# QKV stage: bv added by TensorE, v split out of PSUM, x3 formed by VectorE, v rows stored from ScalarE's queue

## The chip, the cores and the metric

The kernel runs on one core of a Trainium2 chip. The metric is the time of one execution on the device, in microseconds (us); the figure given is the median of several runs. Beside the runs there is one execution under the hardware profiler, and all rows shown come from it. The engines are TensorE (PE; PEld is its weight load), VectorE (DVE), ScalarE (ACT), GpSimd (POOL) and SyncE (SP), which here only issues transfers.

## The reference, cut to what matters

The program is a chain of four layers on B = 8 batches of S = 512 tokens with D = 256 channels, in float32. The change lies in the first part of the third layer, a transformer block whose input is the output of a mixture of experts with two experts a token:

```python
x = _ln(src) * (1.0 + scale) + shift          # src: what the expert layer returns
q = (x @ Wq + bq).reshape(B, S, 16, 16).transpose(0, 2, 1, 3)
k = (x @ Wk + bk).reshape(B, S, 16, 16).transpose(0, 2, 1, 3)
v = (x @ Wv + bv).reshape(B, S, 16, 16).transpose(0, 2, 1, 3)
...
x = x + (ctx @ Wo + bo)                       # ctx: attention's output
```

The stage forms x from the expert rows, and from it q, k, v and the sum x + bo, which the kernel calls x3 and which a later stage takes up as the residual. Matrix products are made of float32 numbers split in two parts, high and low, of a type that TensorE multiplies at one pass: each product is high x high + high x low + low x high.

## The kernel before, in words

Stages follow one another with a barrier between them: routing, experts, QKV (`stage_qkv`, lines 1292 to 1633), attention, feed-forward. Only `stage_qkv` changes. It loops over the 8 batches. A batch is four tiles of 128 tokens (TT = 4) by two halves of 128 channels (DC = 2). Each engine runs its own list of instructions in the order in which the code writes them, and semaphores join the lists. The lists overlap the batches: while q and k of batch b are worked on, batch b + 1 is summed and normalised.

- VectorE, per turn b of the loop: `mix(b + 1)` forms the gated sum of the two gathered expert rows (lines 1557 and 1567, four instructions each) and its statistics; `split_qk` takes the low halves of q and k of batch b (line 1594), two before and two after `normalise(b + 1)`, which writes z (line 1582); `split_x(b + 1)` takes the low half of the modulated x (line 1589); `add_bv(b)` adds bv to v out of PSUM (line 1603).
- TensorE: `queries_keys(b)` (line 1453, 24 matmuls), `x_back(b - 1)` transposes x back to rows of tokens (line 1472), `transposes(b + 1)` turns z (line 1442), `values(b)` forms v (line 1463, 24 matmuls). Values and x_back write the same two banks of PSUM, `row_bank`.
- ScalarE: `queries_keys(b)` takes q and k out of PSUM, whole and high half (lines 1507 and 1511); `x3_out(b - 1)` copies x_back's result out of PSUM (line 1519); `modulate(b + 1)` applies scale and shift to z (line 1496); `v_out(b)` casts v to its high half (line 1526).
- GpSimd: `root` raises the variance to the power -1/2 (line 1406); `gather` issues indirect transfers for batch b + 3 (line 1401); `add_bo` adds bo to x3 (line 1415); `v_low` takes the low half of v (line 1411).
- SP issues all plain transfers of the stage, in order: eight stores of q and k (line 1357), the store of x3 of the batch before (line 1367), the load of x three batches ahead (line 1348), the store of v (line 1362). At the end it waits until all stores have landed.

v's low and high halves stand in one tile, `v_parts`, in rows of 33 numbers a head and token tile: 16 high, a one, 16 low.

Of the kernel before, what the change touches and what calls it, by code (L numbers as in the profile page):

```python
# [7 lines left out]
ALU = mybir.AluOpType  # L8
# [1283 lines left out]
def stage_qkv(nc, w, k):  # L1292
# [4 lines left out]
    with ExitStack() as ctx:  # L1297
# [14 lines left out]
        v = m.sb("v", [P, TT, D])  # L1312
# [17 lines left out]
        v_ps, v_added = m.sem("v_ps"), m.sem("v_added")  # L1330
        v_high, v_split = m.sem("v_high"), m.sem("v_split")
        x3_ps, x3_sb, x3_ready = m.sem("x3_ps"), m.sem("x3_sb"), m.sem("x3_ready")
# [4 lines left out]
        def v_views(h):  # L1337

            by_token = lambda ap: ap.rearrange("p h t d -> p t h d")
            return (by_token(v_parts[h][:, :, :, 0:HD]), by_token(v_parts[h][:, :, :, HD + 1:VW]),  # L1340
                    v[:].rearrange("p t (h d) -> p t h d", d=HD))

        with nc.Block() as block:  # L1343

            @block.sync
            def _(eng):
                def load(b):
                    eng.dma_start(x[b % 2][:], tokens(k["y0"][b])).then_inc(x_loaded[b % 2], 16)
# [11 lines left out]
                def store_v(b):  # L1360
                    eng.wait_ge(v_split, b + 1)
                    eng.dma_start(k["v_rows"][b * H:(b + 1) * H].rearrange("h p n -> p h n"),
                                  v_parts[b % 2][:].bitcast(F32).rearrange("p h t n -> p h (t n)")).then_inc(v_stored[b % 2], 16)

                def store_x3(b):
                    eng.wait_ge(x3_ready, b + 1)
                    eng.dma_start(tokens(k["x3"][b]), x3[b % 2][:]).then_inc(x3_stored[b % 2], 16)

                for b in two:
                    load(b)  # L1370
                eng.wait_ge(z_ready, 1)
                load(2)

                for j, (tile, loaded) in enumerate(zip(k["first_bias"], k["first_bias_loaded"])):
                    eng.dma_start(tile[:], head_bias(w, j)).then_inc(loaded, 16)
                eng.dma_start(k["first_mask"][:], k["mask"][:, 0]).then_inc(k["first_mask_loaded"], 16)
                for b in range(B):
                    store_qk(b)
                    if b > 0:
                        store_x3(b - 1)  # L1380
                    if b + 3 < B:
                        eng.wait_ge(z_ready, b + 2)
                        load(b + 3)
                    store_v(b)
                store_x3(B - 1)
                for h in two:
                    eng.wait_ge(qk_stored[h], 16 * 8 * (PAIRS + 1))
                    eng.wait_ge(v_stored[h], 16 * (PAIRS + 1))
                    eng.wait_ge(x3_stored[h], 16 * (PAIRS + 1))

            @block.gpsimd
            def _(eng):
# [15 lines left out]
                def v_low(b):  # L1408
                    eng.wait_ge(v_high, b + 1)
                    hi, lo, whole = v_views(b % 2)  # L1410
                    eng.tensor_tensor(lo, whole, hi.bitcast(F32), ALU.subtract).then_inc(v_split, 1)

                def add_bo(b):
                    eng.wait_ge(x3_sb, b + 2)
                    eng.tensor_tensor(x3[b % 2][:], x3[b % 2][:], k["bo"][:].unsqueeze(1).to_broadcast([P, TT, D]), ALU.add
                                      ).then_inc(x3_ready, 1)

                half = TT // 2
# [5 lines left out]
                for b in range(B):  # L1424
                    if b + 1 < B:
                        root(b + 1)
                    if b + 3 < B:
                        gather(b + 3, range(half))
                    if b > 0:
                        add_bo(b - 1)  # L1430
                    if b + 3 < B:
                        gather(b + 3, range(half, TT))
                    v_low(b)
                add_bo(B - 1)

            @block.tensor
            def _(eng):
# [18 lines left out]

                def values(b):
                    eng.wait_ge(x3_sb, b + 1)
                    for t in range(TT):
                        rows = slice(t * P, (t + 1) * P)  # L1460
                        for c in range(DC):
                            for q, (wt, xt) in enumerate(pairs):
                                last = eng.matmul(row_bank[t // 2][:, t % 2 * D:(t % 2 + 1) * D], xt[b % 2][:, c, rows],
                                                  wt[2][:, c, :], start=(c == 0 and q == 0), stop=(c == DC - 1 and q == 2))
                    last.then_inc(v_ps, 1)

                def x_back(b):
                    eng.wait_ge(v_added, b + 1)
# [7 lines left out]
                eng.sem_inc(x3_sb, 1)  # L1476
                transposes(0)
# [10 lines left out]
            def _(eng):  # L1488
# [26 lines left out]
                def x3_out(b):  # L1515
                    eng.wait_ge(x3_stored[b % 2], 16 * (b // 2 + 1))
                    eng.wait_ge(x3_ps, b + 1)
                    for j in two:
                        last = eng.copy(x3[b % 2][:, j * TT // 2:(j + 1) * TT // 2, :].rearrange("p t d -> p (t d)"), row_bank[j][:])
                    last.then_inc(x3_sb, 1)  # L1520

                def v_out(b):
                    eng.wait_ge(v_stored[b % 2], 16 * (b // 2 + 1))
                    eng.wait_ge(v_added, b + 1)
                    hi, _, whole = v_views(b % 2)
                    eng.copy(hi, whole).then_inc(v_high, 1)

                eng.sem_inc(qk_split, 4)
                for h in two:
                    eng.sem_inc(qk_stored[h], 16 * 8)  # L1530
                    eng.sem_inc(v_stored[h], 16)
                    eng.sem_inc(x3_stored[h], 16)
# [3 lines left out]
                for b in range(B):  # L1536
                    queries_keys(b)
                    if b > 0:
                        x3_out(b - 1)
# [3 lines left out]
                x3_out(B - 1)  # L1543

            @block.vector
            def _(eng):
                def mix(b):
                    step = Chain(eng, dve, 5 if b == 0 else 8 + 2 * TT + 3 * (b - 1) - 2)
# [48 lines left out]
                def add_bv(b):  # L1597
                    if b > 0:
                        eng.wait_ge(v_split, b)
                    eng.wait_ge(v_ps, b + 1)  # L1600
                    for j in two:
                        rows = slice(j * TT // 2, (j + 1) * TT // 2)
                        last = eng.tensor_tensor(v[:, rows, :], row_bank[j][:].rearrange("p (t d) -> p t d", d=D),
                                                 k["bv"][:].unsqueeze(1).to_broadcast([P, TT // 2, D]), ALU.add)
                    last.then_inc(v_added, 1)

                step = Chain(eng, dve)
                step(eng.memset(ones[:], 1.0))
# [4 lines left out]
                step(last)  # L1613
                eng.sem_inc(set_once, 1)
# [7 lines left out]
                for b in range(B):  # L1622
                    if b + 1 < B:
                        mix(b + 1)
                    for n in two:
                        split_qk(b, n)
# [6 lines left out]
                    add_bv(b)  # L1633
# [786 lines left out]
```

## Time and profile before

| | us |
|---|---|
| median of 3 runs | 1813.19 (1808.64 to 1814.11) |
| the profiled execution | 1812.52 |
| its span, first to last instruction | 1810.8 |
| the stretch 686 to 881 us, the changed stage | 195 |
| the stretch 881 to 1550 us, attention | 669 |

The rows below come from four views. The busy time by stretches has, for each stretch: start and end in us from the span's start, its length, then the busy us of PE, PEld, DVE, ACT and POOL with the number of instructions in brackets, the mean granted clock of TensorE as a share of full speed, the mean busy share of the 16 DMA engines, and GB/s. A timeline has a line for each run of like instructions: start in us, duration in us from the first start to the last end, engine, line of the code, operation, output<-inputs, shapes, count; in square brackets how long the engine had been idle before it and what ended that wait. The duration of one instruction overlaps the next one's start a little. For SP's queue the duration is that of the issue, not of the transfer. The list of DMA issues gives the time from issue to landing.

### The profile page before, as it was taken

The numbers are of one execution on the slowest core, as the hardware profiler recorded it, in microseconds if no ns is written. First come the engines' busy times: TensorE is split into PE (matmuls) and PEld (weight loads), VectorE is DVE, ScalarE is ACT, GpSimd is POOL, SyncE is SP. The second block draws the span as 40 slices with busy tenths as digits, with TensorE's granted clock in tenths as the row PEclk, the third lists the DMA queues.
The fourth block names the chain that finished last, engine by engine and source line by source line (L and its number), as shares of the span: only waits on it lengthen the run. The fifth ranks groups of instructions, "written<-read, shape, count | busy, mean of one in ns | idle before, by whom it ended". The sixth has DMA issues, their size and how long they took to land. (4 is left out here: it accounts for less than half of the span.)

```text
span 1810.8 us, 38056 instructions
## 1 busy us (share of the span) xinstructions
PE 1583.0 (87%) x10427; PEld 1293.1 (71%) x10427; DVE 1463.3 (81%) x3314; ACT 1283.2 (71%) x2419; POOL 898.5 (50%) x652
## 2 busy tenths in 40 slices
PE   5674299999999993676499999999999999599998
PEld 3342299999999992665377777777777777488887
DVE  3776588888888884886499999999999999456765
ACT  2586366666667662565499999999999999454553
POOL 2267400000000005773599988989989999123443
PEclk9786599999999996887799999999999999799999
DMA  2635667677776654787798888888888888111210
GB/s 64 215 134 181 243 226 240 228 226 227 235 235 227 222 178 170 242 260 234 238 280 264 260 275 254 270 266 269 264 261 275 259 257 259 54 30 41 70 39 32
DMA packets 216499, 371.30 MB, mean 205 GB/s; under 512 B 46981, under 2 KB 148294, under 8 KB 199558
## 3 DMA queue, kind: packets, MB, share of 16 engines
q1 hardware_dynamic: 210054, 353.85, 61.8%
q0 software_dynamic: 6400, 16.92, 2.7%
q8 instruction: 20, 0.33, 0.1%
q14 instruction: 25, 0.20, 0.0%
HBM read 301.71 MB, written 68.98 MB: 205 GB/s over the span
## 5 line engine op out<-in xcount | busy, mean ns | idle before, releaser
L1894 ACT ACTIVATE att_probs<-att_negated,att_neg_max 128x512 f32<-128x512 f32 x512 | 373.0, 729 | 21.7 <-DVE att_neg_max L1941 21.7
L1950 DVE TENSOR_TENSOR att_pT_lo<-att_pT_bank,att_pT_hi 128x512 fp32r<-128x512 f32 x512 | 351.2, 686 | 0.4 <-ACT att_pT_hi L1902 0.3
L1401 POOL DMA_INDIRECT qkv_e_row<-scratch_e_rows,kept_row_i x64 | 65.4, 1022 | 502.6 <-POOLq L1108 484.6
L1848 PE MATMUL att_pT_bank<-kept_ident,att_probs 128*128 128x128 f32 x2048 | 307.4, 273 | 0.0
L1902 ACT CAST att_pT_hi<-att_pT_bank 128x512 fp32r<-128x512 f32 x512 | 296.0, 578 | 5.5 <-PE att_pT_bank L1848 0.2
L1848 PEld LDWEIGHTS att_pT_bank<-kept_ident,att_probs 128*128 128x128 f32 x2048 | 255.3, 140 | 43.9 <-issue 0.7
L1839 PE MATMUL att_score_bank<-att_qk 128*128 128x512 f32 x512 | 241.4, 472 | 21.9 <-DMA att_qk<-scratch_qk_rows 19.8
L1860 PE MATMUL att_mix_bank<-att_pT_hi,att_v 128*33 128x512 f32 x512 | 222.1, 434 | 1.1 <-ACT att_mixed L1908 1.1
L1860 PE MATMUL att_mix_bank<-att_pT_lo,att_v 128*33 128x512 f32 x512 | 201.6, 394 | 0.0
L1202 PE MATMUL moe_down_bank<-moe_w_hi,moe_hid_hi 128*128 128x256 f32 x624 | 179.9, 288 | 0.9 <-DVE moe_hid_lo L1267 0.7
L1941 DVE CUSTOM_DVE_ANT_0 att_negated<-att_score_bank,attention_ahead_bias 128x512 f32<-128x512 f32 x256 | 175.3, 685 | 6.3 <-PE att_score_bank L1839 1.9
L1188 PE MATMUL moe_up_bank<-moe_xT_hi,moe_w_hi 128*128 128x256 f32 x624 | 177.5, 284 | 2.8 <-DVE moe_xT_lo L1248 2.8
L1941 DVE CUSTOM_DVE_ANT_0 att_negated<-att_score_bank,att_bias 128x512 f32<-128x512 f32 x256 | 175.3, 685 | 5.2 <-POOL att_bias L1786 0.9
L1188 PE MATMUL moe_up_bank<-moe_xT_lo,moe_w_hi 128*128 128x256 f32 x624 | 177.2, 284 | 0.0
L1188 PE MATMUL moe_up_bank<-moe_xT_hi,moe_w_lo 128*128 128x256 f32 x624 | 177.2, 284 | 0.0
L1202 PE MATMUL moe_down_bank<-moe_w_hi,moe_hid_lo 128*128 128x256 f32 x624 | 176.5, 283 | 0.0
L1202 PE MATMUL moe_down_bank<-moe_w_lo,moe_hid_hi 128*128 128x256 f32 x624 | 176.5, 283 | 0.0
L1786 POOL TENSOR_TENSOR attention_ahead_bias<-attention_ahead_bias,attention_ahead_mask 128x2048 f32<-128x2048 f32 x32 | 131.1, 4117 | 16.3 <-POOLq L1343 11.2
L1839 PEld LDWEIGHTS att_score_bank<-att_qk 128*128 128x128 f32 x512 | 96.8, 189 | 53.5 <-DMA att_qk<-scratch_qk_rows 20.1
L1786 POOL TENSOR_TENSOR att_bias<-att_bias,attention_ahead_mask 128x2048 f32<-128x2048 f32 x32 | 131.9, 4122 | 2.2 <-DMA att_bias<-in_fside_Bx16xSxS_dram 2.2
L1786 POOL TENSOR_TENSOR attention_ahead_bias<-attention_ahead_bias,att_mask 128x2048 f32<-128x2048 f32 x32 | 131.1, 4119 | 3.6 <-issue 2.4
L1786 POOL TENSOR_TENSOR att_bias<-att_bias,att_mask 128x2048 f32<-128x2048 f32 x32 | 131.9, 4121 | 0.0
(356 smaller groups left out, 4164.5 us busy)
## 6 DMA issues: line engine op xcount, KB each, us to landing
attention_ahead_bias<-in_fside_Bx16xSxS_dram SPq DMA_DIRECT2D x64, 1024.0 KB, 5.5
att_bias<-in_fside_Bx16xSxS_dram SPq DMA_DIRECT2D x64, 1024.0 KB, 5.5
moe_w<-in_L_cond_exp_w_dram SPq DMA_DIRECT2D x58, 1024.0 KB, 7.1
att_qk<-scratch_qk_rows SPq DMA_DIRECT2D x384, 64.0 KB, 5.0
moe_ahead_w<-in_L_cond_exp_w_dram SPq DMA_DIRECT2D x20, 1024.0 KB, 5.8
scratch_e_rows<-moe_out SPq DMA_DIRECT2D x39, 256.0 KB, 2.1
scratch_v_rows<-qkv_v_parts SPq DMA_DIRECT2D x8, 1056.0 KB, 11.0
att_v<-scratch_v_rows SPq DMA_DIRECT2D x128, 66.0 KB, 4.4
```

Of the source, the lines that this page charges most:

```text
L1188: last = eng.matmul(up_bank[f // 2][:, (f % 2) * SLOTS:(f % 2 + 1) * SLOTS], lhsT, rhs, start=(q == 0), stop=(q == len(pairs) - 1))
L1202: last = eng.matmul(down_bank[:, t * D:(t + 1) * D], lhsT, rhs[h][:, f, :], start=(f == 0 and q == 0), stop=(f == FC - 1 and q == 2))
L1401: eng.indirect_dma_start(e_row[b % 2][j][:, t, :], None, k["e_rows"], bass.IndirectOffsetOnAxis(k["row_i"][:, at:at + 1], 0)).then_inc(don ...
L1786: eng.tensor_tensor(flat, flat, mask[half][:].rearrange("p t s -> p (t s)"), ALU.add).then_inc(bias_masked, 1)
L1839: eng.matmul(bank, qk[j][:, 0, t * P:(t + 1) * P].bitcast(F32R), qk[j][:, 1, :].bitcast(F32R), start=True, stop=True).then_inc(scores_ps, 1)
L1848: last = eng.transpose(pT_bank[s % 4][:, c * P:(c + 1) * P], probs[s % 4][:, c * P:(c + 1) * P], k["ident"][:])
L1860: last = eng.matmul(mix_bank[0:VW, :], v[j][:, c, :].bitcast(F32R), pT[:, c, :], start=(c == 0 and n == 0), stop=(c == TT - 1 and n == 1))
L1894: eng.activation(probs[s % 4][:], negated[s % 4][:], ACT.Exp, bias=neg_max[s % 4][:], scale=-1.0).then_inc(probs_ready, 1)
L1902: eng.copy(pT_hi[j][:, :, t * P:(t + 1) * P], pT_bank[s % 4][:].rearrange("p (c q) -> p c q", q=P)).then_inc(pT_high, 1)
L1941: eng.tensor_tensor_reduce(negated[s % 4][:], score_bank[s % 2][:], bias[j][:, t, :], -1.0, BIG, ALU.add, ALU.min, neg_max[s % 4][:]).then ...
L1950: eng.tensor_tensor(pT_lo[j % 2][:, :, cols], pT_bank[s % 4][:].rearrange("p (c q) -> p c q", q=P), pT_hi[j][:, :, cols].bitcast(F32), ALU ...
```

## The change

TensorE adds bv to v itself: after the six matmuls of a token tile come two more, whose weights are a matrix with ones in its first row and zeros elsewhere, and whose moving operands are the high and low halves of bv. ScalarE then takes v's high half straight from the two PSUM banks, one copy a bank, and VectorE the low half, one subtraction a bank (`split_v`); the tile `v` and GpSimd's `v_low` are gone. x3 with bo is taken from PSUM by VectorE in two additions (`x3_out`, now between the first and the second q/k subtraction), in place of ScalarE's copy and GpSimd's `add_bo`. The store of v moves from SP's queue to ScalarE's, for batch b - 1 after the q/k activations of batch b and for the last batch at the end. GpSimd keeps the power and the gathers.

```diff
-        v = m.sb("v", [P, TT, D])
+        first_row = m.sb("first_row", [P, P], F32R)
+        bv_parts = [m.sb(f"bv_{part}", [P, D], F32R) for part in ("hi", "lo")]
...
-            return (by_token(v_parts[h][:, :, :, 0:HD]), by_token(v_parts[h][:, :, :, HD + 1:VW]),
-                    v[:].rearrange("p t (h d) -> p t h d", d=HD))
+            return by_token(v_parts[h][:, :, :, 0:HD]), by_token(v_parts[h][:, :, :, HD + 1:VW])
+
+        def in_bank(j):
+            return row_bank[j][:].rearrange("p (t h d) -> p t h d", h=H, d=HD)
...
                 def store_x3(b):
-                    eng.wait_ge(x3_ready, b + 1)
+                    eng.wait_ge(x3_sb, b + 2)
                     eng.dma_start(tokens(k["x3"][b]), x3[b % 2][:]).then_inc(x3_stored[b % 2], 16)
...
-                    store_v(b)
...
                         root(b + 1)
                     if b + 3 < B:
-                        gather(b + 3, range(half))
-                    if b > 0:
-                        add_bo(b - 1)
-                    if b + 3 < B:
-                        gather(b + 3, range(half, TT))
-                    v_low(b)
-                add_bo(B - 1)
+                        gather(b + 3, range(TT))
...
+                def add_bv(t):
+
+                    for n, part in enumerate(bv_parts):
+                        last = eng.matmul(row_bank[t // 2][:, t % 2 * D:(t % 2 + 1) * D], first_row[:], part[:], start=False,
+                                          stop=(n == 1))
+                    return last
+
                 def values(b):
                     eng.wait_ge(x3_sb, b + 1)
                     for t in range(TT):
@@ -1461,11 +1448,12 @@
                         for c in range(DC):
                             for q, (wt, xt) in enumerate(pairs):
                                 last = eng.matmul(row_bank[t // 2][:, t % 2 * D:(t % 2 + 1) * D], xt[b % 2][:, c, rows],
-                                                  wt[2][:, c, :], start=(c == 0 and q == 0), stop=(c == DC - 1 and q == 2))
+                                                  wt[2][:, c, :], start=(c == 0 and q == 0), stop=False)
+                        last = add_bv(t)
...
-                    eng.wait_ge(v_added, b + 1)
+                    eng.wait_ge(v_split, b + 1)
...
+                eng.wait_ge(set_once, 1)
                 transposes(0)
...
+                def store_v(b):
+                    eng.wait_ge(v_split, b + 1)
+                    eng.dma_start(k["v_rows"][b * H:(b + 1) * H].rearrange("h p n -> p h n"),
+                                  v_parts[b % 2][:].bitcast(F32).rearrange("p h t n -> p h (t n)")).then_inc(v_stored[b % 2], 16)
 
                 def v_out(b):
                     eng.wait_ge(v_stored[b % 2], 16 * (b // 2 + 1))
-                    eng.wait_ge(v_added, b + 1)
-                    hi, _, whole = v_views(b % 2)
-                    eng.copy(hi, whole).then_inc(v_high, 1)
+                    eng.wait_ge(v_ps, b + 1)
+                    hi, _ = v_views(b % 2)
+                    for j in two:
+                        eng.copy(hi[:, j * TT // 2:(j + 1) * TT // 2], in_bank(j)).then_inc(v_high, 1)
...
                 for b in range(B):
                     queries_keys(b)
                     if b > 0:
-                        x3_out(b - 1)
+                        store_v(b - 1)
                     if b + 1 < B:
                         modulate(b + 1)
                     v_out(b)
-                x3_out(B - 1)
+                    if b == B - 1:
+                        store_v(b)
...
+                def x3_out(b):
+                    eng.wait_ge(x3_stored[b % 2], 16 * (b // 2 + 1))
+                    eng.wait_ge(x3_ps, b + 1)
+                    for j in two:
+                        last = eng.tensor_tensor(x3[b % 2][:, j * TT // 2:(j + 1) * TT // 2, :],
+                                                 row_bank[j][:].rearrange("p (t d) -> p t d", d=D),
+                                                 k["bo"][:].unsqueeze(1).to_broadcast([P, TT // 2, D]), ALU.add)
+                    last.then_inc(x3_sb, 1)
+
+                def split_v(b):
+                    hi, lo = v_views(b % 2)
                     for j in two:
...
+                        eng.wait_ge(v_high, 2 * b + j + 1)
+                        last = eng.tensor_tensor(lo[:, rows], in_bank(j), hi[:, rows].bitcast(F32), ALU.subtract)
+                    last.then_inc(v_split, 1)
+
+                for h in two:
+                    eng.sem_inc(x3_stored[h], 16)
                 step = Chain(eng, dve)
+                eng.memset(z[:, 0, 0:P], 0.0)
+                eng.memset(z[0:1, 1, 0:P], 1.0)
...
+                step(eng.tensor_copy(first_row[:], z[:, 0, 0:P]))
+                eng.tensor_copy(first_row[0:1, :], z[0:1, 1, 0:P])
+                step(eng.tensor_copy(bv_parts[0][:], k["bv"][:]))
+                step(eng.tensor_tensor(bv_parts[1][:], k["bv"][:], bv_parts[0][:].bitcast(F32), ALU.subtract))
                 eng.sem_inc(set_once, 1)
...
                 for b in range(B):
                     if b + 1 < B:
                         mix(b + 1)
-                    for n in two:
-                        split_qk(b, n)
+                    split_qk(b, 0)
+                    if b > 0:
+                        x3_out(b - 1)
+                    split_qk(b, 1)
                     if b + 1 < B:
                         normalise(b + 1)
                     for n in two:
                         split_qk(b, DC + n)
                     if b + 1 < B:
                         split_x(b + 1)
-                    add_bv(b)
+                    split_v(b)
+                x3_out(B - 1)
```

## Rows read from the trace of the kernel before

**Rows 1.** Busy time by stretches, stretch of the changed stage (columns above)

```profile
686.00:881.00 195.00, 103.33 (x512) 90.25 (x512) 125.19 (x242) 89.64 (x122) 113.71 (x89) 0.75 0.74 232
```

**Rows 2.** Timeline of VectorE, one steady batch (columns above)

```profile
740.38 1.39 DVE L1582 TENSOR_SCALAR qkv_z<-qkv_x,qkv_mv,qkv_rstd 128x256 f32<-128x256 f32 x4 [0.34 <-POOL qkv_rstd L1406]
...
745.32 3.95 DVE L1589 TENSOR_TENSOR qkv_xT_lo<-qkv_xT,qkv_xT_hi 128x512 fp32r<-128x512 f32 x2 [2.35 <-ACT qkv_xT_hi L1496]
749.20 1.27 DVE L1603 TENSOR_TENSOR qkv_v<-qkv_row_bank,kept_bv 128x512 f32<-128x512 f32 x2
750.39 1.66 DVE L1557 SCALAR_TENSOR_TENSOR qkv_x<-qkv_e_row,qkv_gate,qkv_x 128x256 f32<-128x256 f32 x4
752.08 4.29 DVE L1567 SCALAR_TENSOR_TENSOR qkv_x<-qkv_e_row,qkv_gate,qkv_x 128x256 f32<-128x256 f32 x4
...
758.33 1.29 DVE L1594 TENSOR_TENSOR qkv_qk_lo<-qkv_qk,qkv_qk_hi 128x512 fp32r<-128x512 f32 x2
759.96 1.39 DVE L1582 TENSOR_SCALAR qkv_z<-qkv_x,qkv_mv,qkv_rstd 128x256 f32<-128x256 f32 x4 [0.33 <-POOL qkv_rstd L1406]
```

**Rows 3.** Timeline of GpSimd, tensor operations of the same batch

```profile
745.73 2.38 POOL L1415 TENSOR_TENSOR qkv_x<-qkv_x,kept_bo 128x1024 f32<-128x1024 f32 x1
...
753.41 2.27 POOL L1411 TENSOR_TENSOR qkv_v_parts<-qkv_v,qkv_v_parts 128x1024 fp32r<-128x1024 f32 x1
758.51 1.41 POOL L1406 TENSOR_TENSOR qkv_rstd<-qkv_var,kept_half 128x4 f32<-128x4 f32 x1 [2.83 <-DVE qkv_var L1577]
```

**Rows 4.** Timeline of VectorE, first batches of the stage

```profile
694.60 0.49 DVE L1557 SCALAR_TENSOR_TENSOR qkv_x<-qkv_e_row,qkv_gate,qkv_x 128x256 f32<-128x256 f32 x1 [3.11 <-DMA qkv_e_row<-scratch_e_rows,kept_row_i]
...
715.71 1.67 DVE L1557 SCALAR_TENSOR_TENSOR qkv_x<-qkv_e_row,qkv_gate,qkv_x 128x256 f32<-128x256 f32 x4 [1.01 <-DMA qkv_e_row<-scratch_e_rows,kept_row_i]
...
721.06 1.29 DVE L1594 TENSOR_TENSOR qkv_qk_lo<-qkv_qk,qkv_qk_hi 128x512 fp32r<-128x512 f32 x2
```

**Rows 5.** Timeline of all engines at the stage's last z

```profile
838.39 2.33 POOL L1415 TENSOR_TENSOR qkv_x<-qkv_x,kept_bo 128x1024 f32<-128x1024 f32 x1
838.44 3.40 DVE L1582 TENSOR_SCALAR qkv_z<-qkv_x,qkv_mv,qkv_rstd 128x256 f32<-128x256 f32 x4 [0.32 <-POOL qkv_rstd L1406]
```

**Rows 6.** Timeline of TensorE, same batch: v, then q and k, then x_back

```profile
743.45 0.56 PE L1463 MATMUL qkv_row_bank<-kept_Wv_hi,qkv_xT_hi 128*128 128x256 f32 x1
...
746.82 0.28 PE L1463 MATMUL qkv_row_bank<-kept_Wv_hi,qkv_xT_lo 128*128 128x256 f32 x1
746.93 0.28 PE L1463 MATMUL qkv_row_bank<-kept_Wv_lo,qkv_xT_hi 128*128 128x256 f32 x1
748.81 0.47 PE L1453 MATMUL qkv_qk_bank<-qkv_xT_hi,kept_Wq_hi 128*128 128x512 f32 x1 [1.61 <-DVE qkv_xT_lo L1589]
...
754.47 1.04 PE L1472 MATMUL qkv_row_bank<-kept_ident,qkv_xT 128*128 128x128 f32 x8
```

**Rows 7.** Timeline of ScalarE, the same batch

```profile
745.84 0.79 ACT L1496 ACTIVATE qkv_xT_hi<-qkv_zT_bank,kept_ada_shift,kept_ada_scale 128x512 fp32r<-128x512 f32 x1
750.56 1.09 ACT L1526 CAST qkv_v_parts<-qkv_v 128x1024 fp32r<-128x1024 f32 x1 [3.93 <-DVE qkv_v L1603]
...
757.57 1.17 ACT L1519 COPY qkv_x<-qkv_row_bank 128x512 f32<-128x512 f32 x2
763.41 0.78 ACT L1496 ACTIVATE qkv_xT<-qkv_zT_bank,kept_ada_shift,kept_ada_scale 128x512 f32<-128x512 f32 x1 [4.67 <-PE qkv_zT_bank L1442]
```

**Rows 8.** Timeline of SP's queue: first store of batches 2 and 5, last two

```profile
759.05 5.29 SPq L1357 DMA_DIRECT2D scratch_qk_rows<-qkv_qk_hi  x1
...
820.36 5.05 SPq L1357 DMA_DIRECT2D scratch_qk_rows<-qkv_qk_hi  x1
...
869.58 2.37 SPq L1362 DMA_DIRECT2D scratch_v_rows<-qkv_v_parts  x1
871.99 3.59 SPq L1367 DMA_DIRECT2D scratch_x<-qkv_x  x1
```

**Rows 9.** DMA issues by what they move: count, KB each, median us to landing

```profile
scratch_v_rows<-qkv_v_parts SPq DMA_DIRECT2D x8, 1056.0 KB, 11.0
```

More of the change, by code:

```diff
@@ L1329, in stage_qkv @@
         qk_ps, qk_sb, qk_split = m.sem("qk_ps"), m.sem("qk_sb"), m.sem("qk_split")
-        v_ps, v_added = m.sem("v_ps"), m.sem("v_added")
+        v_ps = m.sem("v_ps")
         v_high, v_split = m.sem("v_high"), m.sem("v_split")
-        x3_ps, x3_sb, x3_ready = m.sem("x3_ps"), m.sem("x3_sb"), m.sem("x3_ready")
+        x3_ps, x3_sb = m.sem("x3_ps"), m.sem("x3_sb")
         qk_stored, v_stored, x3_stored = ([m.sem(f"{name}_stored{h}") for h in two] for name in ("qk", "v", "x3"))
@@ L1358, in store_qk @@
                                           src[b % 2][:, n, :].bitcast(F32)).then_inc(qk_stored[b % 2], 16)
[L1360 to L1363, printed above, removed]
                 def store_x3(b):
-                    eng.wait_ge(x3_ready, b + 1)
+                    eng.wait_ge(x3_sb, b + 2)
                     eng.dma_start(tokens(k["x3"][b]), x3[b % 2][:]).then_inc(x3_stored[b % 2], 16)
@@ L1406, in root @@
                     eng.tensor_tensor(rstd[:], var[:], k["half"][:, 0:TT], ALU.pow).then_inc(rstd_ready, 1)
[L1408 to L1418, printed above, removed]
                 gather(0, range(TT))
@@ L1513, in queries_keys @@
                         last.then_inc(qk_sb, 1)
[L1515 to L1520, printed above, removed]
+                def store_v(b):
+                    eng.wait_ge(v_split, b + 1)
+                    eng.dma_start(k["v_rows"][b * H:(b + 1) * H].rearrange("h p n -> p h n"),
+                                  v_parts[b % 2][:].bitcast(F32).rearrange("p h t n -> p h (t n)")).then_inc(v_stored[b % 2], 16)
                 def v_out(b):
                     eng.wait_ge(v_stored[b % 2], 16 * (b // 2 + 1))
-                    eng.wait_ge(v_added, b + 1)
-                    hi, _, whole = v_views(b % 2)
-                    eng.copy(hi, whole).then_inc(v_high, 1)
+                    eng.wait_ge(v_ps, b + 1)
+                    hi, _ = v_views(b % 2)
+                    for j in two:
+                        eng.copy(hi[:, j * TT // 2:(j + 1) * TT // 2], in_bank(j)).then_inc(v_high, 1)
                 eng.sem_inc(qk_split, 4)
@@ L1531, in _ @@
                     eng.sem_inc(v_stored[h], 16)
-                    eng.sem_inc(x3_stored[h], 16)
                 eng.wait_ge(set_once, 1)
@@ L1547, in mix @@
                 def mix(b):
-                    step = Chain(eng, dve, 5 if b == 0 else 8 + 2 * TT + 3 * (b - 1) - 2)
+                    step = Chain(eng, dve, 8 if b == 0 else 11 + 2 * TT + 3 * (b - 1) - 2)
                     h = b % 2
@@ L1595, in split_qk @@
                                       ).then_inc(qk_split, 1)
[L1597 to L1600, printed above, removed]
+                def x3_out(b):
[8 more added lines that the diff above has]
+                    hi, lo = v_views(b % 2)
                     for j in two:
                         rows = slice(j * TT // 2, (j + 1) * TT // 2)
-                        last = eng.tensor_tensor(v[:, rows, :], row_bank[j][:].rearrange("p (t d) -> p t d", d=D),
-                                                 k["bv"][:].unsqueeze(1).to_broadcast([P, TT // 2, D]), ALU.add)
-                    last.then_inc(v_added, 1)
+                        eng.wait_ge(v_high, 2 * b + j + 1)
[3 more added lines that the diff above has]
+                    eng.sem_inc(x3_stored[h], 16)
                 step = Chain(eng, dve)
+                eng.memset(z[:, 0, 0:P], 0.0)
+                eng.memset(z[0:1, 1, 0:P], 1.0)
                 step(eng.memset(ones[:], 1.0))
```

## The prediction

> **What bounds the kernel now.** I read the busy time by stretches first. The changed stage is the stretch of 195 us, and no engine in it is full: VectorE 125 us, GpSimd 114, TensorE 103, ScalarE 90 [rows 1]. So the stage is held by an order of hand-overs, and the next view is the order of VectorE's work over one batch [rows 2]. From the end of one batch's z (740.38 + 1.39 = 741.77) to the end of the next (759.96 + 1.39 = 761.35) is 19.58 us. Call this the period; all positions below count from the end of z, 741.77. VectorE waits in it only 2.35 us (for ScalarE's xT_hi) and 0.33 us (for GpSimd's power).
>
> The reader is to see two instructions in it that are far too long. The first four gated sums of `mix` take 1.66 us, the second four, the same operation on the same shape, 4.29 [rows 2]; GpSimd's subtraction for v's low half runs from 753.41 to 755.68 inside that stretch [rows 3]. The two subtractions of split_x take 3.95 us, and GpSimd's bo addition runs from 745.73 to 748.11 inside that one [rows 2, 3]. Where GpSimd runs no such operation, in the first batches, the whole of `mix` up to the first q/k subtraction takes 721.06 - 715.71 = 5.35 us [rows 4] against 758.33 - 750.39 = 7.94 in the steady batch [rows 2]. And where the bo addition lands on z instead, z takes 3.40 us instead of 1.39 [rows 5]. So it is GpSimd's operation that stretches whatever VectorE does beside it, by about its own length; two operations per batch, 2.27 and 2.38 us.
>
> **The change part by part.** It takes both GpSimd tensor operations out. Count a new period from the end of z.
>
> *bv by TensorE.* Values start at +1.68 (743.45) and their last matmul ends at 746.93 + 0.28 = 747.21, +5.44 [rows 6]. Added are two matmuls for each of four token tiles, eight, of the shape of the others (128x128 weights, 256 columns). At the end of that stretch one matmul starts 0.11 to 0.12 us after another [rows 6], so 8 x 0.117 = 0.94 us, and v's sum is ready at +6.38. Bounds: they stand in TensorE's queue ahead of the sum that ScalarE waits for, so they cannot cost less than 8 x 0.11 = 0.9; all at twice the fast pace (the low clock), 1.9. I take 0.94.
>
> *v split out of PSUM.* Now: two additions of bv on VectorE (1.27 us [rows 2]), then ScalarE's cast (1.09), then GpSimd. New: ScalarE copies v's high half from each bank. The nearest row is its x3 copy from the same banks, two in 1.17 us [rows 7]; the second ends at +6.48 + 1.2 = +7.7. The destination has runs of 16 numbers at a stride; the cast now writes the same tile, 1024 columns in 1.09 [rows 7], so the stride costs nothing I can see. VectorE then subtracts from each bank; nearest is the bv addition from the same banks, 0.64 each [rows 2]. The first hides behind ScalarE's second copy; the second ends at about +8.4. Now VectorE is through with bv at 750.39, +8.62: a draw, with 0.94 us of matmuls and a hand-over to ScalarE in place of 2 us of stretched split_x (which ends now at 749.27, and then at about +5.6: 746.63 + 0.05 + 0.69). Bounds: ScalarE 0.55 (half the cast) to 1.09 a copy, VectorE 0.64 to 1.14 (half of GpSimd's 2.27) a subtraction; the upper ends put the split's end 1.0 + 0.5 us later, 1.5 a batch.
>
> *What queues behind the new wait.* VectorE now waits in split_v for ScalarE, with `mix` of the next batch behind it; what is late there is TensorE's values, not ScalarE, which is done with xT_hi at 746.63 [rows 7]. TensorE's x_back waits for the split instead of the bv sum; the split is done at +8.4, and TensorE comes there only after q and k.
>
> *mix.* From +8.4, 5.35 us [rows 4]: +13.75. First q/k subtraction 0.62 (half of 1.29 less the overlap [rows 2]): +14.37.
>
> *x3 from PSUM by VectorE.* It stands between the q/k subtractions, so z is queued behind it: two additions, as the bv ones, 1.24 us. Its wait: q and k ran from 748.81 to 754.47, 5.66 us, after a wait of 1.61 for split_x [rows 6]. That wait goes, so q and k follow at +6.38, x_back ends at 6.38 + 5.66 + 1.04 = +13.1, 1.3 us before VectorE wants it. If TensorE loses more than that, z is late by the excess. x3_out ends at +15.6, the second subtraction at +16.2, z at +16.2 + 1.39 = +17.6; the 0.33 us for the power is covered by these additions. ScalarE loses 1.17 us a batch and needs it nowhere.
>
> *New period 17.6 against 19.58.* In the batch ahead of 741.77 only `mix` was stretched, and the later split and x3's additions eat that up: I take 0. From 741.77, the third z, to the last, 838.44 + 3.40 = 841.84 [rows 5], are five steps, 100.1 us; new 5 x 17.6 = 88.1. Gain 12.0 us.
>
> *Start.* Six small VectorE instructions stand ahead of the gate. At most 0.64 each, 3.8 us, estimated from the bv additions of 512 columns; theirs are 128 or 256, so about 1.4. VectorE then waits 3.11 us for the first gathered rows [rows 4], which hides it but for at most 0.7 once; I take 0. It cannot gain, as the gathers start without it.
>
> *Stores.* The v store moves from SP's queue to ScalarE's, behind the q/k activations and ahead of modulate. No row shows a store issued from ScalarE. ScalarE is idle from the end of those activations (757.57, where x3's copy now starts) to modulate (763.41), 5.84 us [rows 7]. The longest issue in these rows, 5.29 [rows 8], still fits, so I cost it at 0; above 5.84 each us costs one a batch. On SP, ten issues a batch are left of eleven, and x3's waits for VectorE before the second q store could, so x's load goes out no later. At the end SP issues to 871.99 + 3.59 = 875.6, 33.7 after the last z [rows 8], long after compute; the same bytes drain behind a stage that ends 12 us earlier. Lower end 0; upper end what the last v store took from SP and held up behind it, 2.37 + 3.59 = 6.0 [rows 8]. I take 0: the bytes are the same.
>
> *Sum.* The profiled execution took 1812.52 us (span 1810.8 and 1.7 around it), 0.7 under the median of the runs. 1812.5 - 12.0 = 1800.5; on the median 1801.
>
> What the skill says of the main term: the Trainium skill, page "SBUF — State Buffer", section "Who interferes with whom", has it that a VectorE instruction with two SBUF inputs and a GpSimd one that reads SBUF exclude each other for a whole instruction, and that one with at most one SBUF input, outside the modes that use both ports, does not. By that rule the new PSUM operations can meet no such stop. The trace agrees on the stretch [rows 2, 3]. It does not on the power, which reads SBUF for 1.41 us (758.51) right beside the q/k subtractions, two SBUF inputs each, and leaves them at 1.29 for the pair; by the rule they would be stopped too, and one such stop stays in the new period, 1.4 us, 7 in five batches: 1807. I go by the row; 1807 lies inside the forecast's own range and chance.
>
> **Rivals.**
>
> *The stores set the pace.* From 759.05 to 820.36 SP issued three batches, 33 transfers, almost without a gap: 20.4 us a batch, more than the period [rows 8]. If that is the time the transfers need and not the time they were given, shorter compute only lengthens the queue, and the stage ends where it does now: 1809 to 1812, say 1811. For it: the queue was full, and the v store takes 11.0 us to land [rows 9]. Against it: a batch's 5.29 us issue is the first q store standing behind v's, which on another queue it would not; the gathers run beside SP's stores already, so two queues do work side by side. The skill's rule speaks for it: page "DMA: Bandwidth & Descriptors", section "Issuing engines are not separate DMA queues", has all transfers on the same engines, so that a second issuer saves only issue time. By it the 5.29 would come back as a longer transfer. Chance 0.14.
>
> *ScalarE is held by its own store (slower).* If ScalarE stands still until the v store has landed, 11.0 us [rows 9], instead of having issued it, modulate comes 11.0 - 5.84 = 5.2 us late in six batches: +31 - 12 = +19, 1831. It decides from 5.84 + 2.0 = 7.8 us of holding a batch. Against it: no issue here lasts longer than 5.29, and that with another store ahead in its queue, while ScalarE's queue is empty. Chance 0.05.
>
> *The stretched operations stay long,* because something else than GpSimd's two operations stretches them. Then `mix` is 2.6 us longer and the period 20.2: 0.6 a batch more than now, five times, 1815. Rows 5 speak against it: the stretch went where GpSimd's operation went. Chance 0.03.
>
> *TensorE stays at its high level.* The mean granted clock of the stretch is 0.75 [rows 1]: after 5.8 us of idling (755.51 to 761.35) TensorE begins each batch at the lower of its two levels, 1.2 GHz, and the first values matmul takes 0.56 us instead of 0.28 [rows 6]. The idling shrinks to 17.6 - 13.1 = 4.5. If it then stayed at 2.4 GHz, values would take 24 x 0.117 = 2.8 instead of 3.76 and the transposes about 0.8 less: 1.8 a batch, nine in all, 1792. A wait of 1.61 us does not bring the clock down (0.47 for 512 columns right after it [rows 6]), 5.8 does, and 4.5 is nearer to that. Chance 0.03.
>
> **How the numbers follow.** Forecast 0.75. Its own range: 12.0 less the upper ends of the split (1.5 x 5) gives 1808, plus the 6.0 at the end gives 1794.5. The range reaches up over the paced case and down to the fast clock: 1793 to 1811, which with the cases outside and the ends of those inside leaves out about 2 in 10. About 0.3%, 5.4 us, is what a measurement of this kernel can tell from no change. Faster: the forecast and the fast clock, 0.78; same: the paced case, 0.14; slower: the held ScalarE and the stretched operations, 0.08.
>
> **What would show it.** In VectorE's order: both halves of `mix` at 1.66, split_x at 0.69 a piece with ScalarE's pauses, a period near 17.6. In TensorE's: 32 matmuls for v, q and k right behind them without a wait. In ScalarE's: v's copies in pairs of about 0.57, modulate released by TensorE and not late. In SP's queue: gaps between batches. The prediction is wrong if VectorE's `mix` waits for x or for gathered rows (the transfers pace it), if modulate starts later than 2.1 us after z, if x3_out waits for TensorE, or if the period is right and the stage still ends near 881.

## The result, and the profile after

The changed kernel took 1829.78 us (median of 4 runs, 1827.53 to 1832.32) where the kernel before took 1813.52 beside it: a ratio of 1.0091, 95% interval 1.0075 to 1.0107. It is some 16 us slower; the forecast was 12 faster. The profiled execution took 1827.53 us with a span of 1825.8.

First the busy time by stretches, now from 686 to the stage's end at about 896 (columns as in [rows 1]):

```profile
686.00:896.00 210.00, 107.69 (x576) 94.91 (x576) 107.42 (x263) 82.56 (x114) 77.98 (x73) 0.76 0.71 214
```

VectorE's work fell from 125 to 107 us and GpSimd's from 114 to 78, and the stage grew by some 15. So the work went away as intended, and something else sets the time. VectorE's timeline shows what (columns as in [rows 2]):

```profile
757.66 1.42 DVE L1570 TENSOR_SCALAR qkv_z<-qkv_x,qkv_mv,qkv_rstd 128x256 f32<-128x256 f32 x4
...
766.29 1.29 DVE L1599 TENSOR_TENSOR qkv_v_parts<-qkv_row_bank,qkv_v_parts 128x512 fp32r<-128x512 f32 x2 [1.63 <-ACT qkv_v_parts L1514]
767.49 1.66 DVE L1545 SCALAR_TENSOR_TENSOR qkv_x<-qkv_e_row,qkv_gate,qkv_x 128x256 f32<-128x256 f32 x4
769.19 1.67 DVE L1555 SCALAR_TENSOR_TENSOR qkv_x<-qkv_e_row,qkv_gate,qkv_x 128x256 f32<-128x256 f32 x4
...
773.43 1.28 DVE L1589 TENSOR_TENSOR qkv_x<-qkv_row_bank,kept_bo 128x512 f32<-128x512 f32 x2
...
775.25 1.42 DVE L1570 TENSOR_SCALAR qkv_z<-qkv_x,qkv_mv,qkv_rstd 128x256 f32<-128x256 f32 x4
...
789.65 1.67 DVE L1545 SCALAR_TENSOR_TENSOR qkv_x<-qkv_e_row,qkv_gate,qkv_x 128x256 f32<-128x256 f32 x4 [4.72 <-DMA qkv_x<-scratch_y]
...
813.19 1.67 DVE L1545 SCALAR_TENSOR_TENSOR qkv_x<-qkv_e_row,qkv_gate,qkv_x 128x256 f32<-128x256 f32 x4 [5.33 <-DMA qkv_x<-scratch_y]
...
873.53 1.29 DVE L1589 TENSOR_TENSOR qkv_x<-qkv_row_bank,kept_bo 128x512 f32<-128x512 f32 x2 [9.23 <-DMA scratch_x<-qkv_x]
895.48 0.91 DVE L1977 MEMSET att_qk<- 128x1024 f32 x1 [20.66 <-PEq L1346]
```

As far as 776.67 the stage runs as forecast: both halves of `mix` take 1.66 and 1.67, and from one end of z to the next it is 776.67 - 759.08 = 17.59 us. Then `mix` waits for x's load, 12.8 us in three batches; the last x3_out waits 9.23 us for an earlier store of x3 to free its buffer; and the next stage's first memset stands 20.66 us behind the last of the arithmetic.

SyncE's queue, which answers to [rows 8], shows why the load is late. From 755.95 on it never pauses; the first q store of each batch starts at 755.95, 776.84, 801.68 and 822.48:

```profile
755.95 0.85 SPq L1360 DMA_DIRECT2D scratch_qk_rows<-qkv_qk_hi  x1
...
776.84 3.85 SPq L1360 DMA_DIRECT2D scratch_qk_rows<-qkv_qk_hi  x1
780.74 1.93 SPq L1360 DMA_DIRECT2D scratch_qk_rows<-qkv_qk_lo  x1
...
796.62 5.02 SPq L1351 DMA_DIRECT2D qkv_x<-scratch_y  x1
801.68 4.53 SPq L1360 DMA_DIRECT2D scratch_qk_rows<-qkv_qk_hi  x1
...
822.48 3.90 SPq L1360 DMA_DIRECT2D scratch_qk_rows<-qkv_qk_hi  x1
...
881.79 3.81 SPq L1365 DMA_DIRECT2D scratch_x<-qkv_x  x2
```

That is (822.48 - 755.95) / 3 = 22.2 us a batch for ten issues. Before it was 20.4 for eleven, v's store among them. The view of DMA issues (count, KB each, median us to landing) has all that shares the engines later; v's line answers to [rows 9], and those of x's load and x3's store were 8.5 and 8.3 before:

```profile
scratch_v_rows<-qkv_v_parts ACTq DMA_DIRECT2D x8, 1056.0 KB, 23.5
...
qkv_x<-scratch_y SPq DMA_DIRECT2D x8, 512.0 KB, 13.0
scratch_x<-qkv_x SPq DMA_DIRECT2D x8, 512.0 KB, 14.0
```

One line of the kernel before was not read for the prediction. It is the first of the next stage in VectorE's timeline:

```profile
880.87 0.91 DVE L1971 MEMSET att_qk<- 128x1024 f32 x1 [16.98 <-PEq L1343]
```

VectorE was through at 863.89 and then stood 17 us, behind the end of the block, where SyncE's program waits until every store of the stage has landed (lines 1386 to 1389 of the kernel before). The arithmetic was not what ended the stage before the change either: ScalarE and GpSimd still formed the last x3 behind VectorE, but GpSimd's addition for it was done at 867.32 + 2.33 = 869.65, 11 us ahead of the next stage, while SyncE was still issuing earlier stores [rows 8].

### The profile page after: what moved, and what is told of

It is laid out like the page before. It is cut to its first block and busy times, and to the rows that moved or that the text cites. A ratio compares the mean times of both kernels' runs of the same rounds, so it can differ in the third digit from the quotient of the medians.

```text
span 1825.8 us, 38176 instructions
## 1 busy us (share of the span) xinstructions
PE 1585.9 (87%) x10491; PEld 1297.4 (71%) x10491; DVE 1445.0 (79%) x3336; ACT 1276.0 (70%) x2411; POOL 862.5 (47%) x636
```

## The experiments

**Which part costs the time.** Two kernels part v's queue from the arithmetic. The first is the changed kernel with v's store on SyncE's queue again:

```diff
# SyncE, behind load(b + 3)
+                    store_v(b)
...
# ScalarE
-                        store_v(b - 1)
...
```

> The changed kernel with one part undone: v's store goes back to SyncE's queue, behind x's load, as before the change; the arithmetic stays on its new engines. Theory A (the second queue is the cause: v's 1056 KB, let onto the DMA engines beside the 256 KB stores of q and k, slows these from about 1.35 to 2.1 us each, so that one batch on SyncE's queue takes 21 us, although nothing of v is on it): the queue falls back to the 15.8 us a batch that it took before (v's 5.05 us among them), which is under the new 17.6 us period of arithmetic, mix no longer waits for x's load, and the time is 1797 to 1806 us. Theory B (the queue that v takes is indifferent; the DMA engines can't take one batch's stores in less than about 19.5 us): the period is that of before and the time 1811 to 1815 us. Theory C (the faster arithmetic itself makes the stores bunch and collide): still over 1822 us.

1814.27 us, ratio to before 0.9997 (0.9978 to 1.0017): theory B's time, and 8 us above theory A's range. The new arithmetic alone is worth nothing here. `mix` waits only 2.5 us in all for x's load, but VectorE, done at 861.2, then waits for the end of the block. VectorE's timeline, first line of the next stage:

```profile
883.85 0.91 DVE L1976 MEMSET att_qk<- 128x1024 f32 x1 [22.62 <-PEq L1346]
```

The second is the kernel before with only that store moved to ScalarE, behind the queries and keys:

> The kernel before with the one part alone: only v's store moves to ScalarE's queue, issued as in the changed kernel right behind the queries and keys of the next batch; all arithmetic stays where it was. Theory A (second queue is the cause): stores of q and k stretch to about 2 us, a batch on SyncE's queue takes about 21 us against a period of 19.6, x's load comes late and x3's last store too: 1820 to 1832 us. Theory B (queue indifferent): 1811 to 1816 us, as before. Theory C (it takes the faster arithmetic): 1811 to 1816 us as well.

1831.64 us, ratio 1.0094 (1.0069 to 1.0119), in theory A's range. So neither theory holds whole: the transfers limit the stage with v on SyncE too, as B has it, and the queue is not indifferent, as A has it. The whole loss is the queue of v's store, with the old arithmetic as with the new: some 18 us here, 15.5 between the changed kernel and the run before this one. The same 45.0 MB of the stage kept the 16 DMA engines busy (share and GB/s times time, summed over stretches of 5 us; a mean of the 16) for 143.0 us in the kernel before and 143.5 in the changed kernel with v on SyncE; with v on ScalarE these became 149.5 and 148.8.

**Is it the load's place in the queue?** The changed kernel, with x's load ahead of the k stores:

```diff
 for n in range(4):
...
+    if n == DC and b + 3 < B:
+        eng.wait_ge(z_ready, b + 2)
+        load(b + 3)
...
-                    if b + 3 < B:
-                        eng.wait_ge(z_ready, b + 2)
-                        load(b + 3)
```

> The changed kernel with x's load moved forward in SyncE's order: behind the four stores of q, ahead of the four of k and of x3's store. The load is the thing that mix waits for (4.72, 5.33 and 2.77 us), x3_out at the end waits 9.23 us for a store of x3. If only the load's place behind the late queue costs time: the 12.8 us of mix's waits go and the end's waiting stays, 1815 to 1820 us. If the DMA engines are what is short, the stores become later by what the load becomes earlier, their readers (ScalarE for a free q/k buffer, x3_out) wait in mix's place, and the time is 1825 to 1832 us.

1839.54 us, ratio 1.0149 (1.0126 to 1.0173): 10 us slower still, and beyond either range. `mix` no longer waits for x; x3_out waits 17.5 us for stores of x3 and the q subtractions 15.5 for ScalarE, which itself waits 22.1 us in three batches for stores of q and k. The lateness moved, so what is short is what carries the transfers, not the order.

**What the transfers lack.** A mean DMA share of 0.71 to 0.74 looks like room. In stretches in which little but q and k is stored it is half; here the kernel before, then the changed one (busy time by engine, granted clock, DMA share, GB/s):

```profile
861.00:869.00 8.00, 2.59 (x21) 2.15 (x19) 1.29 (x2) 2.16 (x3) 3.86 (x2) 0.93 0.50 161
```

```profile
849.00:852.00 3.00, 3.00 (x20) 2.69 (x19) 0.92 (x3) 1.24 (x3) 0.00 (x0) 1.00 0.52 142
```

That is what eight full engines and eight idle ones would look like. The Trainium skill, page "DMA: Bandwidth & Descriptors", section "Why a DMA increments its semaphore by 16 and not by 1", has a transfer dealt to the largest number of engines, up to 16, that divides the slowest dimension of both its sides. By that rule a store to eight heads, each a separate block of 16 rows, gets eight, and the trace's 0.50 agrees. The next kernel tests it. It is the changed kernel with the four pieces outermost, so that a store is one block; attention's loads (not shown) read the array accordingly:

```diff
-k["qk_rows"][first:first + H // DC, piece:piece + 1].rearrange("h o d s -> h (o d) s")
+k["qk_rows"][piece:piece + 1, first:first + H // DC].rearrange("o h d s -> (o h d) s")
...
-("qk_rows", [B * H, len(QK_PIECES), HD, S], F32)
+("qk_rows", [len(QK_PIECES), B * H, HD, S], F32)
```

> The changed kernel with the scratch array of q and k laid out with its four pieces outermost, so that each 256 KB store of q or k writes one contiguous block of 128 rows of 2 KB and not eight blocks of 16 rows; same bytes, same 2 KB rows, same queues. Theory D (a store of q or k, whose destination has eight blocks, is dealt to only half of the 16 DMA engines, which the DMA share of 0.49 to 0.51 in the stretches of q and k stores before the change speaks for): the stores take 0.7 to 1.1 us, the load is on time, mix does not wait, and the time is 1797 to 1806 us even with v on ScalarE's queue. Without D (only bytes and rows count): no change, 1828 to 1832 us.

1794.81 us, ratio 0.99 (0.9879 to 0.9922): 35 us under the changed kernel, and 2 below theory D's range. The gain lies in this stage: the next one's first memset comes 34.4 us earlier (861.07 for 895.48), and the whole span is 34.4 us shorter. Its last q and k stores run at twice the share, a store's issue takes 0.65 us instead of some 2, and the block ends 6 us after VectorE is done. The busy time by stretches, then SP's queue, then VectorE's timeline:

```profile
849.00:852.00 3.00, 0.93 (x8) 0.72 (x7) 1.29 (x2) 1.10 (x2) 0.00 (x0) 0.96 1.03 389
```

```profile
814.83 0.65 SPq L1360 DMA_DIRECT2D scratch_qk_rows<-qkv_qk_hi  x1
815.52 0.64 SPq L1360 DMA_DIRECT2D scratch_qk_rows<-qkv_qk_lo  x1
```

```profile
861.07 0.91 DVE L1977 MEMSET att_qk<- 128x1024 f32 x1 [5.98 <-PEq L1346]
```

The packet records of the traces bear eight engines out: in the stretch of the kernel before shown above, 8.0 packets of SyncE's queue were under way at a time on average, in 850 to 852 us of this kernel 16.4, and a packet of 2 KB took 84 ns (median) in both. The packets did not become faster; twice as many moved at once.

It could still be the unbroken 256 KB in memory that helped. So a third layout, [heads, 16, 4 pieces, 512], leaves every row 8 KB from the next, all at one stride:

> The changed kernel with a third layout for q and k, the pieces inside the row: a 256 KB store now writes 128 rows of 2 KB that are 8 KB apart, one even stride, nothing contiguous beyond the row. It asks what in the layout mattered. If it is how many blocks the destination has (128 even rows are dealt to all 16 DMA engines, eight blocks to half of them): the DMA share in a stretch of q and k stores is near 1.0 as with the contiguous layout (1.03 at 389 GB/s) and the time 1790 to 1798 us. If it is the contiguous 256 KB in memory: the share stays near 0.5 (0.52 at 142 GB/s in the changed kernel) and the time at 1824 to 1832 us.

1796.28 us, ratio 0.9903 (0.9888 to 0.9917), and a share of 1.05 where little but q and k is stored:

```profile
850.00:852.00 2.00, 1.00 (x9) 0.78 (x7) 0.28 (x1) 0.91 (x2) 0.00 (x0) 1.00 1.05 345
```

It is the number of blocks, not that they touch.

**What the arithmetic is worth then.** The kernel before with the contiguous layout:

> The kernel before with only the layout of the scratch array of q and k changed (pieces outermost, one contiguous block for each 256 KB store). It parts what the layout gives from what the new arithmetic gives. If the stores' half of the DMA engines set the end of the stage before as well (VectorE is done at 863.89 us and waits 16.98 us for the stage's end) and the 19.58 us period is the arithmetic's: the period stays, the waiting at the end falls to about 6 us as in the changed kernel with this layout, 1800 to 1804 us, and the change is worth 7 to 9 us once the stores are out of the way. If the stores stretched the period too, so that the arithmetic's move is worth nothing: 1793 to 1797 us. If the layout helps only beside the change's second queue: 1811 to 1815 us.

1808.2 us, ratio 0.9955 (0.9935 to 0.9976). In the profiled execution the period stays at 19.57. It came out above the range because the end was misjudged: VectorE waits 11.59 us, not 6, since ScalarE's copy and GpSimd's addition for the last x3 follow it, and that store goes out 5.8 us after VectorE is done. Against it the changed kernel in the same layout is 13.4 us faster by the medians, 10 by the ratios (0.99 / 0.9955). In the two traces the five steps from the third z to the last give 10.3 us of it (99.8 to 89.5) and the end behind the last z 3.6 (33.5 to 29.9), where ScalarE's copy and GpSimd's addition are gone; the prediction had no term for that end. Two of the twelve runs here took 1794.32 and 1797.24 us, as short as the changed kernel's; no trace shows either of them, so what made them so is open.

The next run asks whether v's queue still matters where the stores have all engines:

> The changed kernel with v's store back on SyncE's queue and the new layout of q and k: with all 16 DMA engines at work, does it still matter which queue v's store is on? If the 15 to 18 us that ScalarE's queue cost come from v's rows running beside the q and k rows on the eight engines that were short: no difference, 1793 to 1798 us. If two queues slow the transfers in any case: 1785 to 1791 us. If ScalarE's queue then helps, because SyncE's is held up to 5 to 8 us by its own descriptors behind a v store: 1798 to 1804 us.

1794.47 us (ratio 0.9897, 0.9877 to 0.9916): no difference.

**v's small rows.** v's store writes 2048 rows of 528 B. Laid out with the partition outermost it is 128 of 8448 B; first with v on ScalarE, then on SyncE, both with the old q and k layout:

```diff
-k["v_rows"][b * H:(b + 1) * H].rearrange("h p n -> p h n")
+k["v_rows"][:, b * H:(b + 1) * H]
...
-("v_rows", [B * H, P, TT * VW], F32)
+("v_rows", [P, B * H, TT * VW], F32)
```

> The changed kernel with the scratch array of v laid out with the partition outermost, so that v's store writes 128 rows of 8448 B where it wrote 2048 rows of 528 B; still 1056 KB from ScalarE's queue, q and k as in the changed kernel. If v's many small rows, running from a second queue beside those of q and k, are what makes the transfers longer (the DMA engines were busy 148.8 us, as a mean of the 16, against 143.5 us with v on SyncE's queue for the same 45.0 MB): busy time falls under 143 us and the time to 1800 to 1815 us. If it is the second queue as such, or only the bytes on eight engines: 1826 to 1832 us.

1821.14 us (ratio 1.0053, 1.0032 to 1.0074), between the two ranges; busy time 136.4 us, 12.4 less.

> The changed kernel with v's store back on SyncE's queue and in 128 rows of 8448 B; q and k keep the layout in which a store has eight blocks. Beside the run with wide rows on ScalarE's queue (1821.14 us) it asks whether the second queue costs time when few, long rows are on it. If the cost of the second queue was v's 2048 small rows running in turn with those of q and k: little is left of it, 1814 to 1821 us. If any second queue beside the q and k stores costs it: 12 us or more under the run on ScalarE's queue, 1800 to 1809 us.

1835.22 us (ratio 1.0106, 1.009 to 1.0123), outside both: on this queue the wide rows cost 21 us by the medians, 20 by the ratios. In its busy time by stretches the DMA share (before the last column) falls below one half, at a lower rate than any stretch above:

```profile
836.00:840.00 4.00, 2.71 (x16) 2.07 (x14) 2.11 (x6) 4.00 (x6) 0.00 (x0) 1.00 0.44 102
```

**Both layouts together**, on the changed kernel, on it with v on SyncE, and on the kernel before:

> The changed kernel with both layouts: q and k in contiguous blocks and v in rows of 8448 B. The arithmetic's period of 17.6 us should set the pace and the wait at the stage's end stay near 6 us: 1792 to 1796 us, as with the q and k layout alone, if that one already took the stores off the path; 1785 to 1791 us if v's small rows still delay the end; over 1796 us if the wide rows of v are worse for the attention stage's loads or are dealt to fewer DMA engines.

> The changed kernel with v on SyncE's queue and both new layouts. With all 16 engines at work and few rows the arithmetic sets the pace and the queue should be indifferent: 1788 to 1793 us, beside the 1790.6 us of the same with v on ScalarE's queue. Over 1794 us if SyncE's one queue delays x's load behind v's store; under 1787 us if two queues still cost something.

> The kernel before with both new layouts and its own arithmetic: what the change is worth where no store is short. The period of 19.58 us stays by its arithmetic in every theory. If the change is worth what its arithmetic was priced at (12.0 us for the stage), this comes to 1800 to 1806 us beside the 1790.6 us of the changed kernel with both layouts; if the earlier runs flattered the change because stores still bound the kernel before, 1792 to 1797 us.

1790.6 us (ratio 0.9872, 0.9851 to 0.9893), the lowest median, though its interval overlaps that of the q and k layout alone, so that a gain from v's wide rows is not shown here; 1793.51 (0.9885, 0.9868 to 0.9901), 0.5 us above its range for an indifferent queue, and not parted from 1790.6 by the intervals; and 1807.79 (0.9962, 0.995 to 0.9975), 1.8 us above its range, for the reason given for the kernel before with one layout (VectorE again waits 11.59 us). All times, us; the kernel before, run again beside each group, came to medians of 1813.1 to 1815.5:

| arithmetic, layout | v on SyncE | v on ScalarE |
|---|---|---|
| old | 1813.5 (before) | 1831.6 |
| new | 1814.3 | 1829.8 (the change) |
| new, v wide | 1835.2 | 1821.1 |
| old, q/k contiguous | 1808.2 | |
| new, q/k contiguous | 1794.5 | 1794.8 |
| new, q/k at one stride | | 1796.3 |
| old, both | 1807.8 | |
| new, both | 1793.5 | 1790.6 |

## Why the prediction was wrong, step by step

*The period* came out as forecast until the stores interfered. From the end of one z (759.08), ScalarE's copies of v ended at +7.67 (forecast +7.7), the split at +8.50 (+8.4), `mix` took 5.34 (5.35), and z ended at +17.59 (+17.6). ScalarE's pair of copies took 1.10, not 1.2 (below, from its timeline), TensorE's eight matmuls delayed nothing beyond their price, and x_back kept no one waiting in these batches:

```profile
765.65 1.10 ACT L1514 CAST qkv_v_parts<-qkv_row_bank 128x512 fp32r<-128x512 f32 x2 [1.72 <-PE qkv_row_bank L1440]
```

Over the five steps, with the q and k layout that lets them run, it is 831.21 - 741.72 = 89.5 us against 100.1 before: 10.6 of the 12.0.

*GpSimd's operations were what stretched VectorE*, as [rows 2, 3] had it; without them nothing is stretched. By the reading of the Trainium skill's rule on the shared port (page "SBUF — State Buffer", section "Who interferes with whom") in the prediction, the power would have stopped a q/k subtraction, too. The subtraction at 755.24, which began first, took 0.68 us, and the one at 757.04, with no power beside it, 0.70. It was the power, from 755.41, that became longer: 1.41 us, where the stage's first one, at 705.16 with no subtraction beside it, took 1.05. So the lower price was right, and its reason incomplete: these two do get in each other's way, and here the power gave way.

*ScalarE was not held by its store.* It issued six of the eight in under 0.5 us, the longest in 5.18, and modulate started 761.14 - 759.08 = 2.06 us after z. That rival is out, and that its 1831 lies near the measured 1829.8 is coincidence.

*TensorE did not stay at its high level.* After 4.70 us of idling the granted clock was 0.50 from 761.00 to 762.20, and the first values matmul took 0.56 us, as before. That rival is out, too.

*Stores* is the step that failed, in three of its sentences. "x's load goes out no later" does not hold: after the fifth z, at 776.67, it went out 20.0 us on, at 796.62; before, it was 13.6 us on (780.98 to 794.56). "The same bytes drain behind a stage that ends 12 us earlier" takes the end of the arithmetic for the end of the stage, and the unread 16.98 us says otherwise. "I take 0: the bytes are the same" was taken without asking how many engines carry those bytes. An upper end of 6.0 came from issues on one queue, and no bound let a second queue slow the first. Two of the signs that the prediction named for being wrong were seen: `mix` waited for x, and, with v on SyncE, the stage ended near 881 (at 883.85) though `mix` ran at its new pace.

*The rival "the stores set the pace"* was what happened, with the wrong price and a chance of 0.14. Its own row, 20.4 us a batch in a full queue [rows 8], was a pace and not just time given: the run with v on SyncE came to 1814 beside its 1811. What it lacked was the slowdown from the second queue, 15 to 18 us. The Trainium skill's section "Issuing engines are not separate DMA queues" (page "DMA: Bandwidth & Descriptors"), weighed there, has a second issuer save issue time and nothing else; the runs show a cost of 15 to 18 us. The argument against the rival, that gathers run beside SyncE's stores already, shows that two queues can work side by side, not that they do so for nothing.

An estimate puts the two halves together. Of the stage's 45.0 MB, q and k are 64 x 256 KB = 16.8. If eight engines carry those, all 16 share the other 28.2 evenly, and a byte costs the same time in either, the eight have 30.9 MB and the rest 14.1; with the eight always busy, the mean share is (1 + 14.1 / 30.9) / 2 = 0.73, and the views show 0.74 before and 0.71 after. That row stands in the prediction [rows 1], and its 0.74 was not asked about.

*Open:* why a second queue slows stores that use eight engines. The extra busy time, 5.3 us as a mean of 16, would be 10.6 on each of eight if it all lay there, most of the 14 us by which the changed kernel's stage is longer than with v on SyncE. The packet records put the extra time on both sides: the 2 KB packets of q and k averaged 100 ns for 94 with v on SyncE, v's 528 B packets 36 ns for 33. They name no engine, so that all of it lay on the eight is not shown. With wide rows the order of the two queues turns round (1835 on SyncE, 1821 on ScalarE), which none of the theories gives. Settled is that both effects are gone once q and k use all the engines (1794.8 beside 1794.5, 1790.6 beside 1793.5).

## What to carry to other kernels

Before shortening a stage's arithmetic, look at what opens the next stage: a long wait behind the last operation says that something else, here the stores, ends the stage, and a faster period then mostly lengthens that wait. Read the DMA share by stretches of a few us with one kind of transfer in each; here a steady 0.5 came from a transfer whose outer dimension had eight parts, and the mean over the stage hid it. Don't take a second queue for free: its store competes with those already running, and here that cost more than the arithmetic would have gained.

## What the runs showed of the hardware that was not expected

Stores of 256 KB to eight blocks ran at a share of 0.50 and 161 GB/s, the same bytes to one block or to 128 evenly spaced rows at 1.03 to 1.05 and 345 to 389 GB/s, with 2 KB packets of 84 ns either way. Moving 1056 KB a batch to a second queue made the same 45.0 MB take 148.8 instead of 143.5 us of DMA time while q and k had eight blocks, and cost nothing measurable once they had not (1794.8 beside 1794.5 us). A GpSimd power of 128x4 numbers took 1.41 us when it started 0.18 us into a VectorE subtraction of two SBUF operands, and 1.05 without one, while the subtraction kept its 0.68.
